# Perceiver layer in fp32: q, u and router transposes behind the key tiles, first subtractions between maxima, last sums in halves, two expert passes ahead of the router

### What is the reference?

```python
# 1. cross-attention
q = rmsnorm(layernorm(x) @ Wq, gq)            # per head
k = rmsnorm(ctx @ Wk, gk)                     # per head
attn = softmax(q @ k.T / sqrt(D))             # over 2048 keys
x = x + (attn @ (ctx @ Wv)) @ Wo
# 2. gated projection
y = layernorm(x)
z, gate = split((layernorm(y) * gamma + beta) @ W_in.T)
x = x + y + (z * sigmoid(clip(z)) * softmax(-dt) * silu(clip(gate))) @ W_out.T
# 3. experts, on y = layernorm(x)
scores = softmax(y @ router_w.T + expert_bias)              # top 4 of 16, weights renormed
x = x + sum over the top 4 of w_e * ((silu(y @ gate_e) * (y @ up_e)) @ down_e)
```

### Which lines change?

- The first q product (slot 4), the transposes of q, and the u products go behind the key tiles of their own slots, on TensorE, ScalarE and VectorE alike; the other q products and the router's transposes stay ahead.
- At the first group's start VectorE does its first two subtractions between the two running maxima of slots 25 and 26 (`cu` of -1 and 0), where the first stood behind both maxima and the second ahead of the slot's scaling.
- The heads of group 1 are added to x one slot earlier (`ADD_LAG`).
- The last group's sums over keys are split: two heads ahead of the value products, two behind.
- Two of the first expert's six passes (first half of the width; the hi part of the tokens times the hi and the lo part of the weights) go ahead of the router's product.

```diff
@@ -62,6 +62,7 @@
     SLOTS = C_AT + G * UNITS
 
     V_SLOT = (39, 43, 54)
+    ADD_LAG = (2, 1, 2)
     K_LATE = (2,) * UNITS + (2, 1, 1) * 4
     FIRST_AT = (10, 17, 26, 37)
     P_SUM = 10
@@ -590,13 +591,20 @@
                 if s == 3:
                     pe.wait_ge(ln_ready, 1)
                     turn(XN, [turned(xn[:, P * a:P * a + P]) for a in range(DA)])
+                if 5 <= s < 8:
+                    q_products(s - 4)
                 if s in (8, 10):
                     if s == 8:
                         pe.wait_ge(ld_wk[1], 16)
                     for n in (s - 8, s - 7):
                         turn(WK0 + n, [turned(wk_sb[:, P * h:P * h + P]) for h in range(4 * n, 4 * n + 4)])
-                if 4 <= s < 8:
-                    q_products(s - 4)
+                if s == 15:
+                    pe.wait_ge(ld_rw, 16)
+                    turn(RW0, [turned(rw_sb[:, P * a:P * a + P], rows=E) for a in range(DA)])
+
+            def after_keys(s):
+                if s == 4:
+                    q_products(0)
                 if s in (11, 12):
                     for n in (2 * s - 22, 2 * s - 21):
                         pe.wait_ge(q_norm, n + 1)
@@ -610,9 +618,6 @@
                             lambda b, i, h=h: nc.tensor.matmul(b[:, P * i:P * i + T], wkT[:, h, :], qT[:, h, :],
                                                                start=True, stop=True)
                             for h in range(4 * n, 4 * n + 4)])
-                if s == 15:
-                    pe.wait_ge(ld_rw, 16)
-                    turn(RW0, [turned(rw_sb[:, P * a:P * a + P], rows=E) for a in range(DA)])
 
             def scores(n):
                 g, kt = n // KT, n % KT
@@ -669,13 +674,14 @@
                                             start=True, stop=True)
                 last.then_inc(sum_done, 1)
 
-            def over_last_keys():
+            def over_last_keys(j0, j1):
 
                 pe.wait_ge(p_odd_seq, KT - P_SUM)
-                for j in range(GH):
+                for j in range(j0, j1):
                     last = nc.tensor.matmul(sum_home(G - 1)[:, j:j + 1], p_odd[:, T * j:T * j + T], ones[:, :],
                                             start=True, stop=True)
-                last.then_inc(sum_done, 1)
+                if j1 == GH:
+                    last.then_inc(sum_done, 1)
 
             def turn_w_in(n):
 
@@ -734,14 +740,16 @@
                 if su % UNITS == 0 and 0 < su <= G * UNITS:
                     turn_max(su // UNITS - 1)
                 k_unit(s)
+                after_keys(s)
                 if s in V_SLOT:
                     over_keys(V_SLOT.index(s))
                     values(V_SLOT.index(s))
                 if s - 1 in V_SLOT:
                     into_out(V_SLOT.index(s - 1))
             pe.wait_ge(ld_win, 16)
-            over_last_keys()
+            over_last_keys(0, GH // 2)
             values(G - 1)
+            over_last_keys(GH // 2, GH)
             into_out(G - 1)
 
 
@@ -781,6 +789,11 @@
                     last = nc.tensor.transpose(dst[:, P * a:P * a + T], xm[:, P * a:P * a + P], ident[:, :])
                 last.then_inc(xT_turned, 1)
             keep_warm(1, w_out_sb[:, 0, 0:DM], gu_bank[0])
+
+            pe.wait_ge(xh_ready, 1)
+            for w, need in ((gu_hi[0], gh_ready), (gu_lo[0], gl_ready)):
+                pe.wait_ge(need, 1)
+                nc.tensor.matmul(gu_bank[0][:, 0:2 * I], xmT_hi[:, 0, :], w[:, 0, :], start=(need is gh_ready), stop=False)
             pe.wait_ge(xT_out_a, 2)
             for a in range(DA):
                 last = nc.tensor.matmul(l_bank[:, 0:E], xmT[:, a, :], rwT[:, a, :], start=(a == 0), stop=(a == DA - 1))
@@ -800,6 +813,9 @@
                 if e >= GU:
                     pe.wait_ge(act_ready, e - GU + 1)
                 for a in range(DA):
+                    if e == 0 and a == 0:
+                        nc.tensor.matmul(gu_bank[0][:, 0:2 * I], xmT_lo[:, 0, :], gu_hi[0][:, 0, :], start=False, stop=False)
+                        continue
                     last = halves_product(gu_bank[e % GU][:, 0:2 * I], (xmT_hi[:, a, :], xmT_lo[:, a, :]),
                                           (gu_hi[e % WS][:, a, :], gu_lo[e % WS][:, a, :]), a == 0, a == DA - 1)
                 last.then_inc(gu_done, 1)
@@ -858,6 +874,25 @@
             def flat(ap):
                 return ap.rearrange("p a b -> p (a b)")
 
+            def q_squares(n):
+                for h in range(GH * n, GH * n + GH):
+                    act.wait_ge(q_copied, h // 4 + 1)
+                    if h >= 4:
+                        act.wait_ge(q_sq, h - 3)
+                    nc.scalar.activation(junk_a[:, h % 4, :], q_bank[h // 4 % 2][:, D * (h % 4):D * (h % 4) + D],
+                                         ACT.Square, accum_out=qsq[:, h:h + 1]).then_inc(q_sq, 1)
+
+            def after_keys(s):
+                if s == 4:
+                    q_squares(0)
+                if s in (11, 12):
+                    act.wait_ge(gg_ready, 1)
+                    for n in (2 * s - 22, 2 * s - 21):
+                        emptied(QT0 + n, flat(qT[:, 4 * n:4 * n + 4, :]), scale=gg_s[:, 0:1])
+                if s in (13, 14):
+                    for n in (2 * s - 26, 2 * s - 25):
+                        emptied(U0 + n, flat(u_hi[:, 4 * n:4 * n + 4, :]))
+
             def before_scores(s):
                 if s == 1:
                     ctx_half(3)
@@ -865,23 +900,11 @@
                     emptied(XN, flat(xnT[:, :, :]), cols=DM)
                 if s in WK_AT:
                     wk_half(WK_AT.index(s) + 1)
-                if 4 <= s < 8:
-                    for h in range(GH * (s - 4), GH * (s - 3)):
-                        act.wait_ge(q_copied, h // 4 + 1)
-                        if h >= 4:
-                            act.wait_ge(q_sq, h - 3)
-                        nc.scalar.activation(junk_a[:, h % 4, :], q_bank[h // 4 % 2][:, D * (h % 4):D * (h % 4) + D],
-                                             ACT.Square, accum_out=qsq[:, h:h + 1]).then_inc(q_sq, 1)
-                if s in (11, 12):
-                    act.wait_ge(gg_ready, 1)
-                    for n in (2 * s - 22, 2 * s - 21):
-                        emptied(QT0 + n, flat(qT[:, 4 * n:4 * n + 4, :]), scale=gg_s[:, 0:1])
+                if 5 <= s < 8:
+                    q_squares(s - 4)
                 if s in (8, 10):
                     n = s - 7
                     emptied(WK0 + n, flat(wkT[:, 4 * n:4 * n + 4, :]))
-                if s in (13, 14):
-                    for n in (2 * s - 26, 2 * s - 25):
-                        emptied(U0 + n, flat(u_hi[:, 4 * n:4 * n + 4, :]))
                 if s == 9:
                     act.wait_ge(dt_neg, 1)
                     nc.scalar.activation(dt_sb[:, :], dt_sb[:, :], ACT.Exp, bias=dstat[:, 0:1], scale=-1.0,
@@ -1081,6 +1105,20 @@
             ctx_low(1)
             ctx_low(2)
 
+            def q_copy(n):
+                dve.wait_ge(q_done, n + 1)
+                nc.vector.tensor_copy(q_sb[:, n * BANK:n * BANK + BANK], q_bank[n % 2][:, :]).then_inc(q_copied, 1)
+
+            def after_keys(s):
+                if s == 4:
+                    q_copy(0)
+                if s in (13, 14):
+                    for n in (2 * s - 26, 2 * s - 25):
+                        dve.wait_ge(pre_a, by(U0 + n, "a"))
+                        nc.vector.tensor_tensor(out=flat(u_lo[:, 4 * n:4 * n + 4, :]), in0=pre_bank[(U0 + n) % 2][:, :],
+                                                in1=flat(u_hi[:, 4 * n:4 * n + 4, :]).bitcast(F32),
+                                                op=ALU.subtract).then_inc(pre_v, 1)
+
             def before_scores(s):
                 if s == 0:
                     dve.wait_ge(ld_x, 16)
@@ -1092,10 +1130,8 @@
                     normed(xn[:, :], x_sb[:, :], 0).then_inc(ln_ready, 1)
                 if s in WK_AT:
                     wk_low(WK_AT.index(s) + 1)
-                if 4 <= s < 8:
-                    n = s - 4
-                    dve.wait_ge(q_done, n + 1)
-                    nc.vector.tensor_copy(q_sb[:, n * BANK:n * BANK + BANK], q_bank[n % 2][:, :]).then_inc(q_copied, 1)
+                if 5 <= s < 8:
+                    q_copy(s - 4)
                 if s == 8:
                     dve.wait_ge(ld_g, 32)
                     nc.vector.scalar_tensor_tensor(out=gg_s[:, :], in0=gcol[:, 0:1], scalar=float(D) ** -0.5,
@@ -1124,13 +1160,6 @@
                         nc.vector.tensor_tensor(
                             out=q4, in0=q4, in1=rq[:, 4 * n:4 * n + 4].unsqueeze(2).to_broadcast([T, 4, D]),
                             op=ALU.mult).then_inc(q_norm, 1)
-                if s in (13, 14):
-                    for n in (2 * s - 26, 2 * s - 25):
-                        dve.wait_ge(pre_a, by(U0 + n, "a"))
-                        nc.vector.tensor_tensor(out=flat(u_lo[:, 4 * n:4 * n + 4, :]), in0=pre_bank[(U0 + n) % 2][:, :],
```

(18 more changed lines are left out.)

### Where does the old version spend its time?

The page is one execution under the profiler, slowest core; times in us unless marked ns, Lnnn a source line. Parts: engine busy times, 40 slices in busy tenths (PEclk is TensorE's granted clock), DMA queues, the critical chain, the costliest instruction groups (busy, mean ns, idle before and its releaser), DMA issues. The chain is left out here.

```text
span 242.5 us, 3729 instructions
## 1 busy us (share of the span) xinstructions
PE 231.6 (96%) x1010; PEld 165.6 (68%) x1010; DVE 180.9 (75%) x331; ACT 175.8 (73%) x670; POOL 99.8 (41%) x150
## 2 busy tenths in 40 slices
PE   6989999999998999999999999999999888999995
PEld 5756768788886567656656757654366776888884
DVE  0855786699978798586887598798699578886631
ACT  3748998778896998869885766784674566977522
POOL 1000275045000489874648988668993102000000
PEclk9999999999999999999999999999999999999999
DMA  6999800000000000000490000035790930000000
GB/s 186 377 377 352 253 0 0 1 3 1 0 1 3 1 0 1 0 3 0 123 332 0 1 3 0 0 116 188 268 341 9 338 110 3 0 0 0 0 3 22
DMA packets 18724, 20.71 MB, mean 85 GB/s; under 512 B 2048, under 2 KB 17168, under 8 KB 18320
## 3 DMA queue, kind: packets, MB, share of 16 engines
q1 hardware_dynamic: 18560, 20.22, 25.0%
q10 hardware_dynamic: 144, 0.26, 0.3%
HBM read 20.35 MB, written 0.13 MB: 84 GB/s over the span
## 5 line engine op out<-in xcount | busy, mean ns | idle before, releaser
L476 POOL TENSOR_TENSOR p_sum<-p_sum,sT 128x512 f32<-128x512 f32 x50 | 66.4, 1328 | 15.1 <-ACT sT L919 8.9
L658 PE MATMUL bank<-sT,ctx_sb 128*128 128x512 f32 x128 | 57.9, 595 | 0.2 <-ACT sT L919 0.2
L959 ACT ACTIVATE bank<-bank 128x128 f32<-128x128 f32 x192 | 51.4, 270 | 6.8 <-PE bank L547 6.6
L1175 DVE TENSOR_TENSOR bank<-sT,bank 128x512 f32<-128x512 f32 x52 | 36.2, 695 | 9.2 <-ACT sT L905 7.6
L919 ACT ACTIVATE sT<-sT 128x1024 f32<-128x1024 f32 x31 | 33.1, 1072 | 11.2 <-DVE sT L1198 11.1
L658 PEld LDWEIGHTS bank<-sT,ctx_sb 128*128 128x128 f32 x128 | 23.5, 189 | 25.5 <-issue 21.0
L905 ACT ACTIVATE sT<-bank,rk 128x128 f32<-128x128 f32 x120 | 33.5, 383 | 7.4 <-PE bank L547 7.2
L1198 DVE TENSOR_TENSOR sT<-sT,bank 128x1024 f32<-128x1024 f32 x31 | 37.2, 1214 | 0.3 <-issue 0.3
L959 ACT ACTIVATION_READ_ACCUMULATOR bank<-bank 128x1 f32 x192 | 37.1, 193 | 0.0
L545 PE MATMUL bank<-u_hi,ctxT_hi 128*128 128x512 f32 x64 | 27.2, 425 | 1.6 <-DVE sT L1157 1.6
L545 PE MATMUL bank<-wk_hi,ctxT_hi 128*128 128x512 f32 x60 | 28.2, 470 | 0.0
(11 more groups left out here) (177 smaller groups left out, 378.8 us busy)
## 6 DMA issues: line engine op xcount, KB each, us to landing
dww<-in_L_ffn_down_proj SPq DMA_DIRECT2D x2, 1792.0 KB, 9.9
guw<-in_L_ffn_gate_proj SPq DMA_DIRECT2D x4, 672.0 KB, 6.0
guw<-in_L_ffn_up_proj SPq DMA_DIRECT2D x4, 672.0 KB, 7.3
wq_sb<-in_L_xattn_Wq SPq DMA_DIRECT2D x1, 2048.0 KB, 11.1
wo<-in_L_xattn_Wo SPq DMA_DIRECT2D x1, 2048.0 KB, 13.0
ctx_sb<-in_ctx SPq DMA_DIRECT2D x4, 256.0 KB, 4.9
wv<-in_L_xattn_Wv SPq DMA_DIRECT2D x1, 1024.0 KB, 8.5
w_in_sb<-in_L_attn_W_in SPq DMA_DIRECT2D x1, 1024.0 KB, 16.1
```

Of the source, the lines that this page charges most:

```text
L476: ins = nc.gpsimd.tensor_tensor(out=acc[:, :], in0=p[:, 0, :] if t == 1 else acc[:, :], in1=p[:, t, :], op=ALU.add)
L658: nc.tensor.matmul(c_home(g)[:, :], ctx_sb[:, kt, :], sT[g % 2][:, kt, :], start=(kt == 0), stop=(kt == KT - 1)).then_inc(c_done, 1)
L959: last = nc.scalar.activation(kj, kj, ACT.Square, accum_out=ssq[:, g, j, t:t + 1])
L1175: ins = nc.vector.tensor_tensor(out=m_all[:, :] if kt == KT - 1 else m_bank[:, :], in0=sT[g % 2][:, kt, :], in1=sT[g % 2][:, 0, :] if kt = ...
```

### How long did it take before?

| what | value |
|---|---|
| time, median of 3 (lowest to highest) | 243.70 us (243.39 to 245.24) |
| the profiled execution's own time | 244.19 us |
| its span in the profile | 242.5 us |
| PE busy | 231.6 us (96%) |
| PEld busy | 165.6 us (68%) |
| DVE busy | 180.9 us (75%) |
| ACT busy | 175.8 us (73%) |
| POOL busy | 99.8 us (41%) |

### What was predicted before the run?

The prediction took TensorE, busy 96% of the span, as the bound. Gains of 0.6 + 0.5 + 1.0 + 0.45 = 2.55 us of 243.7, less 0.2, gave 241.3 us, range 240.2 to 243.2.

### Faster or slower?

Faster: a run takes 0.82% less time than it did.

| | before | after |
|---|---|---|
| time, median of 6 (lowest to highest) | 243.58 us (243.39 to 245.24) | 241.84 us (241.60 to 242.16) |
| the profiled execution's own time | 244.19 us | 241.71 us |
| its span in the profile | 242.5 us | 240.0 us |
| PE busy | 231.6 us | 231.3 us |
| DVE busy | 180.9 us | 181.2 us |

The ratio of the times is 0.9918, with a 95% interval of 0.9900 to 0.9936: 1.74 us faster by the medians. The profiled executions differ by more, 2.48 us, because the one of before was 0.6 us above its median; its waits are to be read with that in mind. Some executions of a kernel take about 1.5 us longer than the rest (245.24 of the six before), so a median also moves with how many of them it holds.

What follows compares the result with a forecast made beforehand.

Steps and rivals of the forecast that it cites:

- first two subtractions apart: First group's start: one VectorE subtraction per slot, between the maxima, brings the scaling about 1.1 us earlier; counted 1.0 us.
- heads of group 1 added a slot earlier: VectorE's earlier additions of heads to x: counted as 0.
- first q product fills the wait for Wq: Slot 4: the q product behind the key tiles gives TensorE work while Wq lands; the 0.6 us wait goes.
- q transposes behind the key tiles: Transposes of q: VectorE gets a slot's key work of time to scale q; the 0.5 us wait goes.
- last sums in halves: Last sums: half behind the value products lets values, their eviction and the output product start about 0.45 us earlier.
- two expert passes ahead of the router: Ahead of the router: they fill a wait, but the first activations' transpose already waits for VectorE's router chain; counted 0.
- 0.2 off: Whole kernel: 0.2 us deducted for gains lost where TensorE, now ahead, meets VectorE or ScalarE.
- case for a slower kernel: Late u delays router transposes and first scores over 1 us, VectorE stalls in head additions, removed waits return: 244.6 us.

### Why was the prediction near in its total and wrong in several of its terms?

The main cause of the measured outcome, 1.74 us or 0.8% faster, is the order of the first two subtractions on VectorE. With that part alone the kernel took 242.52 us beside 243.81, a gain of 1.29 us; with the whole change but that part it gained only 0.48 us. The earlier additions of one group's heads give a part of the rest: with them put back the changed kernel took 242.39 us, 0.55 us more by medians, of which the trace bears out about 0.3. In the traces all else nets to about zero. The intervals are too wide to divide the 0.48 us further.

| step of the prediction | forecast gain | measured |
|---|---|---|
| first two subtractions apart | 1.0 us | 1.29 us, that part alone |
| heads of group 1 added a slot earlier | 0 | 0.55 us by medians, put back; 0.27 us in the trace |
| first q product fills the wait for Wq | 0.6 us | 0.0 us, that part alone |
| q transposes behind the key tiles | 0.5 us | 0.5 us in the trace, given back by the moved u (0.61 us) |
| last sums in halves | 0.45 us | 0.1 us or less by medians, put back; a loss of 0.12 us in the trace |
| two expert passes ahead of the router | 0 | 0 in the trace |
| whole | 2.35 us (after 0.2 off) | 1.74 us |

The total, 241.3 us forecast and 241.84 measured, was near partly by luck: three terms worth 1.55 us together came to nothing, and a larger gain of the subtractions, the unseen gain of the head additions and the 0.2 us taken off made up for part of that. Step by step:

- *The subtractions.* VectorE ran two subtractions, 2.35 us, before it scaled the score tile whose PSUM bank TensorE wanted next, and TensorE stood 1.19 us. Apart, one of them no longer delays the scaling, and the wait goes. The mechanism was right and the small wait that comes back is there (the first eight context matmuls take 3.92 us, before 3.70); the term was sized at 1.0 us and measured 1.29, with an interval (0.7 to 1.7) that holds both. The Trainium skill's "Perfetto Trace Analysis", section "Optimization Strategy", says to find the gaps on the engine that is being optimised and what instruction will end each wait, and then to let it start sooner or finish faster; here the trace agrees: with the two subtractions apart, the 1.19 us gap is gone.
- *The wait for Wq.* The prediction took a 0.6 us DMA wait from a single profiled execution as the gain. With that product moved alone, the kernel took 243.74 us beside 243.73. The failed step is to price a DMA's landing from one execution, and from one that was itself 0.6 us above the median. In that profile the load of Wq took 11.1 us from its issue, in seven other profiles 10.3 to 10.7, with which TensorE would have waited 0.24 us at most.
- *The q transposes and u.* The prediction counted 0.5 us for a wait that goes when the transposes of q stand behind the slot's key tiles. It went, but the same change moved the u products next to the router's transposes, which reuse u's PSUM bank. These then waited 0.61 us for VectorE to write u's low half. The prediction named this in its case for a slower kernel, yet left it out of the sum. With the router's transposes put behind the next key tiles as well, the wait was gone from the trace and the kernel took 241.27 us, against 241.84. The q transposes were not run by themselves, so their 0.5 us is a reading of the trace.
- *The last sums.* The prediction let the value products start when half of the sums was done, 0.45 us earlier. It overlooked their other wait, that the previous group's heads be added: in the changed kernel VectorE ended these at 184.60 us, TensorE the sums' first half at 184.30, and the values started at 184.74 after a wait of 0.44 us. With the sums in one piece again the kernel took 241.94 us, the same, and the values started as long after the first sum, 1.01 us, as with the split, 1.02. In the kernel before, the additions ended at 187.22 and the values started at 187.38, so the 1.02 us of sums had stood in the shadow of VectorE's work all along.
- *The head additions.* The prediction counted 0. But VectorE had 1.1 us of additions right ahead of the last group's maximum, for which TensorE waited 0.69 us in the profile of before, a row that the prediction did not use. One slot earlier, the additions stand where VectorE has slack, and the wait is 0.16 us. Of the 0.5 us won there about half was lost again at the last sums, for which TensorE, now early, had to wait for VectorE: against the changed kernel with the additions in the old slots, its lead was 0.27 us before the maximum, 0.81 at it and 0.54 at the last sums. So the failed step is a price of nothing for work that ends directly ahead of a result that TensorE waits for; the gain is about 0.3 us by the trace and 0.55 by the medians.
- *The expert passes.* As far as the trace shows it was as forecast (they were not run by themselves): they fill time but end nothing sooner. The transpose of the first activations waits for VectorE's routing chain, 0.24 us in the changed kernel. Against the kernel before, the changed one leads by 2.30 us at the router's product and by 2.54 at that transpose, the same 2.54 that it had ahead of the router (the transposes of its input).

### What carries over to other kernels?

Count a wait as a gain only after asking which other wait, on the same instruction, ends next: half of the sums gone won nothing because a second semaphore came 0.44 us later. When work is moved past a filler, look at what it now stands next to and whether that reuses its buffer. And an engine's small off-path work is worth moving when it stands directly ahead of the one result that the busiest engine waits for, though the wait's full length is won only if the engine is not awaited again soon after: here half of 0.5 us came back as a wait 22 us later.

### What was not expected of the hardware?

A DMA wait of 0.6 us in one profiled execution was worth nothing in the median of twelve, 243.74 us against 243.73; the landing of the first loads differs from one execution to the next. The load of Wq took 11.1 us from issue to landing in the profile of before and 10.3 in that of after. The second context load let TensorE wait 0.54 us in the profile of before and not at all in that of after.

The first products can run at half pace, too. The profiled execution of the kernel with the subtractions alone took 243.92 us, 1.4 above that kernel's median. Its early products, from 6.9 us:

```profile
6.90 2.05 PE L541 MATMUL bank<-wk_hi,ctxT_hi 128*128 128x512 f32 x4
```

and before:

```profile
6.35 1.17 PE L541 MATMUL bank<-wk_hi,ctxT_hi 128*128 128x512 f32 x4
```

Four products take 2.05 us where they took 1.17, though the granted clock of that stretch is 1.00 in both profiles, the level of 2.4 GHz. The two had waited for context loads just before, 0.19 and 0.33 us in the slow case, 0.25 and 0.54 in the other. The product that starts at 8.26 us in the profile of before starts at 10.45, 2.2 us later. The Trainium skill's "TensorE: Matmul & The Clock Gate", section "What you observe", says that products are slow at first and that the point of change differs from run to run; the products' times agree with it, 2.05 against 1.17 us, while the clock rows show no difference, so the cause stays open here. The spans of two such profiles do not tell what a change is worth. These two differ by 0.3 us (242.2 and 242.5), and the medians of the kernels by 1.29: 1.0 us of the 2.2 lost at the start was still there when the Wq products ran, and it hid most of the 1.3 us won at 76 us.
